# First attention of a thirteen-part model: the queries' convolution by pairs of outputs, with results two steps later

### What is the reference?

```python
B, S, D = 8, 256, 256          # 2048 rows
HK, KD, VEFF = 16, 128, 256    # heads, key width, value width
...
def _causal_group_conv(x, w, b):        # 4 taps, one group a head
    xc = jnp.pad(xc, ((0, 0), (0, 0), (CK - 1, 0)))
    y = lax.conv_general_dilated(xc, w, window_strides=(1,), padding='VALID', feature_group_count=HK, ...)
    return jnp.transpose(y + b[None, :, None], (0, 2, 1))
...
q = jax.nn.silu(_causal_group_conv(hidden_states @ Wq.T, Wq_conv, bq_conv))
k = jax.nn.silu(_causal_group_conv(hidden_states @ Wk.T, Wk_conv, bk_conv))
v = hidden_states @ Wv.T
gate = jax.nn.sigmoid(hidden_states @ Wg.T + bg)
beta = jax.nn.sigmoid(hidden_states @ Wb.T + bb)
def step(St, xs):
    qt, kt, vt, bt, gt = xs
    St = bt[:, :, None, None] * St + kt[..., None] * vt[:, :, None, :]
    ot = jnp.einsum('bhk,bhkv->bhv', qt, St) * gt[..., None]
    return (St, ot)
...
out = out @ Wo.T
```

### Which lines change?

The queries' convolution is done as the keys' was: ScalarE keeps the even inputs in a tile of their own (EV), VectorE makes the differences (DF), GpSimd their low parts, and two outputs share the product of the even inputs with sums of two taps. Every tile and bank of this is now there twice, and keys come ahead of queries on each engine. GpSimd makes sums of taps for queries too. The result of a window is multiplied and added two steps later instead of one (`result(s - 2)`, `add(s - 2)`), between the keys' and queries' products and the values; the scores of the window before move behind the values. VectorE does its scans ahead of the weights' low part.

```diff
-PAIR_COL = HEAD_COLS
-ALL_COLS = HEAD_COLS + 2 * P
+PAIR_COLS = (HEAD_COLS, HEAD_COLS + 2 * P)
+ALL_COLS = HEAD_COLS + 4 * P
 H2 = S // 2
 EVEN, EDGE = 2, (0, 1)
 EDGE_TAPS = ((2, 0), (3, 1))
+KEYS_FIRST = (1, 0)
...
-        QPH = r.put('QPH', [P, 2, CK - 1 + S + 1], F32R)
-        QPL = r.put('QPL', [P, 2, CK - 1 + S + 1], F32R)
-        KEH = r.put('KEH', [P, 3, 2, H2 + 1], F32R)
-        KEL = r.put('KEL', [P, 3, 2, H2 + 1], F32R)
-        DF = r.put('DF', [P, 2, 2, H2])
+        EH = [r.put(n, [P, 3, 2, H2 + 1], F32R) for n in ('QEH', 'KEH')]
+        EL = [r.put(n, [P, 3, 2, H2 + 1], F32R) for n in ('QEL', 'KEL')]
+        EV = [r.put(n, [P, 2, H2]) for n in ('QEV', 'KEV')]
+        DF = [r.put(n, [P, 2, 2, H2]) for n in ('QDF', 'KDF')]
...
-                    for q in range(2):
-                        if q and (s or not first):
-                            pe.wait_ge(post_done, done + s)
+                    for j, q in enumerate(KEYS_FIRST):
+                        if s or not first:
+                            pe.wait_ge(both_kept, done * 2 + (2 * s - 1 + j))
                         for k in range(KC):
                             last = mm3(bank[q][:, :], weights(hh, PRE_COLS[q][k]), xt(k, n * W, W), k == 0, k == KC - 1)
                         last.then_inc(pre_done, 1)
-                    if s or not first:
-                        scores(s - 1, done)
+                    if s >= 2 or not first:
+                        result(s - 2, done)
                     if n == 0:
                         pe.wait_ge(m_ready, heads + (hh + 1))
                     else:
@@ -1726,42 +1726,37 @@
                             last = mm3(bank[4 + t // 2][:, (t % 2) * D:(t % 2 + 1) * D], xt(k, n * W + t * P, P),
                                        (MH[:, k, :], ML[:, k, :]), k == 0, k == KC - 1)
                     last.then_inc(v_done, 1)
-                    pe.wait_ge(pre_ready, done * 2 + (2 * s + 1))
-                    for c in range(CK):
-                        last = mm3(bank[2][:, :].rearrange('p (b t) -> p b t', b=2), weights(hh, CONV_COLS[0] + c * P),
-                                   (QPH[:, :, c:c + S], QPL[:, :, c:c + S]), c == 0, c == CK - 1)
-                    last.then_inc(conv_done, 1)
-
-                    def moved(part, c):
-                        return KEH[:, part, :, 1 - c:1 - c + H2], KEL[:, part, :, 1 - c:1 - c + H2]
-
-                    pe.wait_ge(pre_ready, done * 2 + (2 * s + 2))
-                    for c in range(2):
-                        last = mm3(bank[1][:, 0:S].rearrange('p (b j) -> p b j', b=2), weights(hh, PAIR_COL + (1 - c) * P),
-                                   moved(EVEN, c), c == 0, c == 1)
-                    last.then_inc(conv_done, 1)
-                    pe.wait_ge(d_lo, done + (s + 1))
-                    for part in EDGE:
+                    if s or not first:
+                        scores(s - 1, done)
+
+                    def moved(q, part, c):
+                        return EH[q][:, part, :, 1 - c:1 - c + H2], EL[q][:, part, :, 1 - c:1 - c + H2]
+
+                    for j, q in enumerate(KEYS_FIRST):
+                        pe.wait_ge(pre_ready, done * 2 + (2 * s + j + 1))
                         for c in range(2):
-                            last = mm3(bank[3][:, part * S:(part + 1) * S].rearrange('p (b j) -> p b j', b=2),
-                                       weights(hh, CONV_COLS[1] + EDGE_TAPS[part][c] * P), moved(part, c), c == 0, c == 1)
-                    last.then_inc(conv_done, 1)
-                    if s or not first:
-                        result(s - 1, done)
+                            last = mm3(bank[q][:, 0:S].rearrange('p (b j) -> p b j', b=2), weights(hh, PAIR_COLS[q] + (1 - c) * P),
+                                       moved(q, EVEN, c), c == 0, c == 1)
+                        last.then_inc(conv_done, 1)
+                        pe.wait_ge(d_lo, done * 2 + (2 * s + j + 1))
+                        if s or not first:
+                            pe.wait_ge(post_done, done * 2 + (2 * s - 1 + j))
+                        for part in EDGE:
+                            for c in range(2):
+                                last = mm3(bank[2 + q][:, part * S:(part + 1) * S].rearrange('p (b j) -> p b j', b=2),
+                                           weights(hh, CONV_COLS[q] + EDGE_TAPS[part][c] * P), moved(q, part, c), c == 0, c == 1)
+                        last.then_inc(conv_done, 1)
 
...
+            result(HK * NW - 2, 0)
             scores(HK * NW - 1, 0)
             result(HK * NW - 1, 0)
...
-
-        def evens():
-
-            return QS[:, 0:S].rearrange('p (b j) -> p b j', b=2)
 
...
-                    act.wait_ge(pre_done, done * 2 + (2 * s + 1))
-                    nc.scalar.activation(QPH[:, :, CK - 1:CK - 1 + S], bank[0][:, :].rearrange('p (b t) -> p b t', b=2),
-                                         ACT.Copy).then_inc(pre_hi, 1)
-                    act.wait_ge(pre_done, done * 2 + (2 * s + 2))
-                    nc.scalar.activation(evens(), halves(bank[1][:, :])[:, 0], ACT.Copy).then_inc(pre_hi, 1)
-                    act.wait_ge(pre_hi, done * 3 + (3 * s + 2))
-                    nc.scalar.activation(KEH[:, EVEN, :, 1:1 + H2], evens(), ACT.Copy).then_inc(pre_hi, 1)
-                    act.wait_ge(d_done, done + (s + 1))
-                    nc.scalar.activation(KEH[:, 0:2, :, 1:1 + H2], DF[:, :, :, :], ACT.Copy).then_inc(d_hi, 1)
+                    for j, q in enumerate(KEYS_FIRST):
+                        act.wait_ge(pre_done, done * 2 + (2 * s + j + 1))
+                        nc.scalar.activation(EV[q][:, :, :], halves(bank[q][:, :])[:, 0], ACT.Copy).then_inc(pre_hi, 1)
+                        act.wait_ge(pre_hi, done * 4 + (4 * s + 2 * j + 1))
+                        nc.scalar.activation(EH[q][:, EVEN, :, 1:1 + H2], EV[q][:, :, :], ACT.Copy).then_inc(pre_hi, 1)
+                    for j, q in enumerate(KEYS_FIRST):
+                        act.wait_ge(d_done, done * 2 + (2 * s + j + 1))
+                        nc.scalar.activation(EH[q][:, 0:2, :, 1:1 + H2], DF[q][:, :, :, :], ACT.Copy).then_inc(d_hi, 1)
                     for q in PIECES_AT[n]:
                         act.wait_ge(raw_in[q], at(nc.scalar, i, 32, 16 * (st.pieces // PIECES + hh + 2)))
                         nc.scalar.activation(HWH[:, 1 - hh, q * PIECE:(q + 1) * PIECE], RAW[:, q, 0:PIECE],
                                              ACT.Copy).then_inc(w_hi, 1)
-                    if s or not first:
-                        scores_hi(s - 1, done)
                     act.wait_ge(v_done, done + (s + 1))
                     for o in range(2):
                         nc.scalar.activation(VH[:, s % 2, 2 * o:2 * o + 2, :],
                                              bank[4 + o][:, :].rearrange('p (t d) -> p t d', t=2), ACT.Copy).then_inc(v_hi, 1)
+                    for j, q in enumerate(KEYS_FIRST):
+                        act.wait_ge(d_lo, done * 2 + (2 * s + j + 1))
+                        act.wait_ge(conv_done, done * 4 + (4 * s + 2 * j + 1))
+                        act.wait_ge(pre_ready, done * 2 + (2 * s + j + 1))
+                        nc.scalar.activation(DF[q][:, 0, :, :], bank[q][:, 0:S].rearrange('p (b j) -> p b j', b=2),
+                                             ACT.Copy).then_inc(both_kept, 1)
+                        if j == 0 and (s or not first):
+                            scores_hi(s - 1, done)
                     act.wait_ge(bias_in, heads + (hh + 1))
-                    act.wait_ge(conv_done, done * 3 + (3 * s + 1))
-                    act.wait_ge(pre_ready, done * 2 + (2 * s + 2))
-                    nc.scalar.activation(QS[:, :], bank[2][:, :], ACT.Silu, bias=HBIAS[:, hh, 0:1]).then_inc(silu_done, 1)
-                    act.wait_ge(d_lo, done + (s + 1))
-                    act.wait_ge(conv_done, done * 3 + (3 * s + 2))
-                    nc.scalar.activation(DF[:, 0, :, :], bank[1][:, 0:S].rearrange('p (b j) -> p b j', b=2), ACT.Copy).then_inc(both_kept, 1)
-                    act.wait_ge(post_done, done + (s + 1))
+                    act.wait_ge(post_done, done * 2 + (2 * s + 1))
                     nc.scalar.activation(KS[:, :], KS[:, :], ACT.Silu, bias=HBIAS[:, hh, 1:2]).then_inc(silu_done, 1)
+                    act.wait_ge(silu_done, done * 2 + (2 * s + 1))
+                    nc.scalar.activation(KH[:, :], KS[:, :], ACT.Copy).then_inc(qk_hi, 1)
+                    act.wait_ge(post_done, done * 2 + (2 * s + 2))
+                    nc.scalar.activation(QS[:, :], QS[:, :], ACT.Silu, bias=HBIAS[:, hh, 0:1]).then_inc(silu_done, 1)
                     act.wait_ge(qg_done, done + (s + 1))
                     nc.scalar.activation(QH[:, :], QG[:, :], ACT.Copy).then_inc(qk_hi, 1)
-                    act.wait_ge(silu_done, done * 2 + (2 * s + 2))
-                    nc.scalar.activation(KH[:, :], KS[:, :], ACT.Copy).then_inc(qk_hi, 1)
 
...
```

(83 more changed lines are left out.)

### What does the profiler show before the change?

The page is one execution under the profiler, slowest core; times in us unless marked ns, Lnnn a source line. Parts: engine busy times, 40 slices in busy tenths (PEclk is TensorE's granted clock), DMA queues, the critical chain, the costliest instruction groups (busy, mean ns, idle before and its releaser), DMA issues.

```text
span 3366.8 us, 59479 instructions
## 1 busy us (share of the span) xinstructions
PE 2920.9 (87%) x20634; PEld 2562.5 (76%) x20634; DVE 2185.4 (65%) x5574; ACT 1437.2 (43%) x3043; POOL 1529.8 (45%) x1494
## 2 busy tenths in 40 slices
PE   8979999999999989796698886859997767977698
PEld 6859989889898878695587775747776756966597
DVE  6756666666666667765735666658886755664755
ACT  3245554545555433343524333435554334433342
POOL 2333443444444323545504344558887454440633
PEclk9989999999999999897799997959998878988899
DMA  2021212121121210233002242610002252330333
GB/s 71 1 73 49 69 53 62 53 59 56 53 69 47 71 38 1 81 112 91 19 18 81 74 124 76 158 54 2 2 2 70 82 154 75 112 97 19 94 93 106
DMA packets 129130, 220.88 MB, mean 66 GB/s; under 512 B 18609, under 2 KB 68145, under 8 KB 128881
## 3 DMA queue, kind: packets, MB, share of 16 engines
q1 hardware_dynamic: 95026, 147.47, 14.4%
q0 software_dynamic: 21216, 57.96, 6.7%
q10 hardware_dynamic: 12672, 12.58, 1.1%
HBM read 170.23 MB, written 47.72 MB: 65 GB/s over the span
## 4 chain that ended last, share of the span: by engine, by line
PE 57%; DVE 17%; issue 10%; POOL 6%; ACT 6%; DMA 3%; POOLq 0%; SPq 0%; DVEq 0%; ACTq 0%
PE bank L514 15%; PE bank L515 14%; PE bank L516 14%; PE bank L2305 3%; PE bank L2321 2%; POOL HWL L1931 2%; PE bank L1203 2%; PE bank L654 2%; DMA MXG<-dxn,IDX 1%; POOL YG L1633 1%; DMA YG<-dyo,POSI 1%; PE bank L1225 1%; POOL KL L1962 1%; DVE DEC L1847 1%; DVE X L1053 1%
## 5 line engine op out<-in xcount | busy, mean ns | idle before, releaser
L1623 POOL DMA_INDIRECT MXG<-dxn,IDX x250 | 236.7, 947 | 323.9 <-PE bank L1203 189.0
L1633 POOL DMA_INDIRECT YG<-dyo,POSI x192 | 186.4, 971 | 183.7 <-DMA dyo<-YS 111.0
L2482 POOL TENSOR_SCALAR SX<-SX,MN 128x256 f32<-128x256 f32 x256 | 233.1, 926 | 57.4 <-DVE MN L2406 57.3
L1615 POOL TENSOR_TENSOR MWL<-RAW,MWH 128x608 fp32r<-128x608 f32 (+2 forms) x118 | 179.9, 1532 | 95.7 <-ACT MWH L1306 89.4
L1962 POOL TENSOR_TENSOR QL<-QG,QH 128x512 fp32r<-128x512 f32 x64 | 83.0, 1297 | 248.6 <-ACT QH L1817 248.6
L2406 DVE CUSTOM_DVE_ANT_0 SX<-bank,FMASK 128x128 f32<-128x128 f32 (+1 forms) x512 | 155.9, 350 | 51.6 <-PE bank L2296 51.5
L1025 POOL TENSOR_TENSOR HL<-HID,HH 128x512 fp32r<-128x512 f32 x56 | 72.3, 1292 | 224.0 <-ACT HH L992 223.6
L514 PE MATMUL bank<-MWH,GH 128*128 x500 | 172.3, 345 | 0.0
L1328 ACT ACTIVATE GH<-bank 128x256 fp32r<-128x256 f32 x250 | 95.8, 384 | 171.0 <-PE bank L1203 170.1
L1931 POOL TENSOR_TENSOR HWL<-RAW,HWH 128x640 fp32r<-128x640 f32 x68 | 113.3, 1676 | 120.1 <-DVE DEC L1848 119.9
L514 PE MATMUL bank<-MWH,SHH 128*128 128x256 f32 x352 | 109.4, 311 | 67.3 <-DVE SHL L1488 48.5
(11 more groups left out here) (450 smaller groups left out, 11206.4 us busy)
## 6 DMA issues: line engine op xcount, KB each, us to landing
dyo<-YS SPq DMA_DIRECT2D x250, 128.0 KB
RAW<-in_wheads SPq DMA_DIRECT2D x68, 320.0 KB, 5.9
RAW<-in_eL SPq DMA_DIRECT2D x64, 304.0 KB, 2.9
BB<-dgates SPq DMA_DIRECT2D x68, 256.0 KB, 3.6
GB<-dgates SPq DMA_DIRECT2D x68, 256.0 KB, 4.3
dxn<-XN ACTq DMA_DIRECT2D x16, 512.0 KB, 4.7
RAW<-in_eL SPq DMA_DIRECT2D x32, 256.0 KB, 2.8
RAW<-in_sL SPq DMA_DIRECT2D x18, 384.0 KB, 3.1
```

Of the source, the lines that this page charges most:

```text
L1615: nc.gpsimd.tensor_tensor(MWL[:, at_:at_ + cols], RAW[:, n % RAW_SLOTS, 0:cols], f32(MWH[:, at_:at_ + cols]), ALU.subtract).then_inc(w_rea ...
L1623: nc.gpsimd.indirect_dma_start(MXG[:, n % XGS, :], None, dxn, bass.IndirectOffsetOnAxis(ap=IDX[:, b:b + 1], axis=0)).then_inc(x_in[n % XGS ...
L1633: nc.gpsimd.indirect_dma_start(YG[:, i % YGS, :], None, dyo[0:m.blocks * P, :], bass.IndirectOffsetOnAxis(ap=POSI[:, c * NT + t:c * NT + t ...
L2482: nc.gpsimd.tensor_scalar(part, part, MN[:, n % RING2, 1:2], None, ALU.subtract).then_inc(s_less1, 1)
```

### How long did it take before?

| | |
|---|---|
| time, median of 3 | 3360.73 us (3355.31 to 3364.11) |
| the profiled execution: own time, span | 3368.62 us, 3366.8 us |
| TensorE matmul busy | 2920.9 us, 87% of the span |
| VectorE busy | 2185.4 us, 65% |
| ScalarE busy | 1437.2 us, 43% |
| GpSimd busy | 1529.8 us, 45% |
| granted TensorE clock, mean | 0.926 |
| the steps of the first attention | from about 219 to 1168 us of the span |

### What happened to the run time?

The kernel now needs 0.61% more time.

The changed kernel takes 3382.49 us (median, 3372.97 to 3387.57) against 3360.89 us before. The ratio is 1.0061, with a 95% interval of 1.0050 to 1.0073: about 21 us slower, where 3329 us had been forecast.

The account below looks back on a forecast made before the run. TensorE was taken as the limit, busy 118.52 of 120 us. 42 us saved - 11 for GpSimd + 2 to 4 given back - 2 at the start = about 32 us, so 3329 us, range 3313 to 3353.

Parts of the forecast that it names:

- TensorE as the limit, and 0.66 us of columns less in a step: First attention's 64 steps: TensorE, busy 118.52 of 120 us, sets the end; queries' matmuls save 0.66 us each step, 42 us.
- No engine replaces TensorE: Per step, VectorE about 10.9 us, ScalarE 8.7 and GpSimd 7.9 after the added work, all below TensorE's 14.1.
- 0.7 us more of waiting for GpSimd in each of 16 heads, 11 us: First step of each head: tap sums now twice delay GpSimd's low parts; TensorE waits 0.7 us more, 11 us in all.
- Another sum of taps at the start, 2 us: At the start, one more tap sum may cost 2 us.
- The strongest way to the other side: Addition behind both differences; evens 1 us later make TensorE wait 0.9 us every step, 58 us, about 3385 us; slower 0.07.
- the ring through VectorE and ScalarE: Each step's chain of differences, addition, scores, weighting, scans, sums, activations, next evens: about 13.4 us, under TensorE's 14.1.

### Why was the prediction wrong?

**The main cause.** The change takes about 41 us of columns from TensorE, but it makes TensorE wait longer in the first step of each head, and most of these waits are paid a second time through the clock. There TensorE stands still for about 2.3 us in the mean (from 722.1 to 724.3 us in the head shown) until GpSimd has the low part of the gated queries, without which it can't start the scores. Within 2 us behind 12 of 15 such waits the clock falls from 2.4 to 1.2 GHz for a while, and matmuls of 256 columns start 0.21 us apart instead of 0.12. An account of the stage can be made from the distances between matmul starts, above the normal 0.12 us (256 columns) and 0.23 us (512). The changed kernel has 43 us of waits at the scores, 21 us more of slow matmuls than before, 10 us at the start of pairs and 6 us of waits for the low part of M (the head's product of value and output weights). Against them stand the 41 us of columns and the 20 us that the kernel before waited at the scores: 80 - 61 = 19 us lost, where the stage grew by 18 us (938.0 to 956.3 us from VectorE's first product of queries and gates to its last) and the kernel by 21.

A kernel with the same convolution by pairs and two moves confirms it. VectorE adds a result ahead of the queries' differences, and ScalarE rounds the values ahead of the next head's weights. It took 3349.0 us against 3360.2 before (ratio 0.9961, 0.9948 to 0.9973). Its waits at the scores are 24 us instead of 43, about 1.4 us each and none of the 15 followed by a lower clock, and the clock's shortfall over 280 to 1120 us (the windows' shortfalls from 1.00, times 120 us) fell from 20.4 to 2.4 us. Its waits for the low part of M rose by 9 us and did not undo this. So the loss hung on where TensorE waits and how long at a time, and not on the convolution by pairs.

**TensorE as the limit, and 0.66 us of columns less in a step: right.** The new matmuls do start 0.12 us apart at full clock, and the step in which nothing is waited for went from 14.69 to 13.49 us. That is more than 0.66 us, because the short wait at the scores, 0.2 to 0.3 us, went as well.

**No engine replaces TensorE: right by busy time, and of no use.** GpSimd has 64 of 120 us of work and VectorE 85. The loss came from one step in four, which a busy time over all steps doesn't show.

**0.7 us more of waiting for GpSimd in each of 16 heads, 11 us: the step that failed.** The place was right and the size three times too small: the waits for the queries' low part last about 2.3 us each, where the wait before was 0.2 to 0.3 us. Three things were left out. The two sums of taps took 5.5 us and not 5.2. They start only behind VectorE's scans, and the scans were late: the new order puts the low parts of the values ahead of them, and these waited because ScalarE now stood 2.6 us for the next head's weights before it took the values (some 0.6 us of this delayed them). And TensorE, with fewer columns, was at the scores sooner.

**The clock: left out.** Every window of the kernel before had a granted clock of 1.00, and the forecast took that for given, so the lower clock stood in the sum at nothing where it cost about 20 us. The waits at the scores in the kernel before were 0.2 to 0.3 us. The page "TensorE: Matmul & The Clock Gate" of the Trainium skill, section "Wait — 56ns, not 53.3ns?", has matmuls start N ÷ 1.2 GHz apart at the lower clock, an estimate of 213 ns for 256 columns; the trace agrees with 0.21 us. With waits of 1.4 us instead of 2.0 us at the same matmul the clock stayed at 1.00 in most windows. The length of a wait doesn't decide it alone: with the two sums of taps in two steps TensorE waited as long at the scores in all (43 us), in single waits of up to 2.5 us, and only 5 of 15 were followed by the lower clock. No run held all else fixed and changed only the length of the wait, so it is not shown where the limit lies.

**Another sum of taps at the start, 2 us: about right, and not where the time went.** VectorE's first product of queries and gates came 2.3 us later (231.06 instead of 228.75 us).

**The start of a pair: not foreseen.** TensorE's loop body grew from 792 to 840 matmuls, each with its own weight load. The kernel before fetched no instructions from 460 to 1160 us, the changed one 51 packets of 16 KB, and at each jump back TensorE stood still some 1.4 to 1.9 us. With the loop written out the gap went, and the kernel took 3375.2 us (1.0054, 1.0037 to 1.0071; the changed kernel has 1.0061, 1.0050 to 1.0073, so that a gain is not clear of noise). The page "Runtime: NRT & Kernel Launch" of the Trainium skill, section "Instruction fetch mechanics", says that "branching breaks sequential prefetch" and that the target's page must then be fetched if it isn't at hand; the trace agrees, with 1.62 us from the last matmul's start to the next one's at such a jump, and an instruction packet in that gap.

**The strongest way to the other side: right in direction, wrong in place and cause.** It was that the addition would hold TensorE 0.9 us in every step, to 3385 us. The time came within 3 us of that by luck, on another path: waits for the addition came to only some 2 us in the changed kernel. It was the next chain in line, though. With the sums of taps in two steps the waits for the queries' low part ended and 32 us of waits for the addition took their place, so that only 10 us came back (3372.0 us). The forecast had added up the ring through VectorE and ScalarE, 13.4 us, for the ordinary step. Around the first step of a head the trace has more on it: M's high and low part, the wait for the weights, and a product of queries and gates that takes 1.27 us beside GpSimd instead of 0.69.

**The order alone.** With keys first and results two steps later, but the queries' convolution as it was, the kernel took 3359.25 us (0.9999, 0.9990 to 1.0009). The reordering neither gained nor lost: 18 us of waits for the addition stand where 11 us for the keys' low part stood.

### What carries over to other kernels?

Where one engine is near 99% busy, add up each chain for the step that carries extra work (here the first of a head), not for the mean step, and do it for every chain that ends at the same matmul: removing the longest one alone gave back 10 us of 21, and another took its place. An in-order engine that waits for a transfer should do so behind the work that others need, not ahead of it; this was tried only together with an earlier addition, and the two gave 33 us. Waits of TensorE of 2 us and more can bring a lower clock with them: here 43 us of waits brought some 20 us of slow matmuls, half as much again. And look after any growth of a loop body whether instruction packets appear in the page where there were none.

### What did the runs show of the hardware?

A product of two SBUF tiles on VectorE (QG, the queries times their gates, 128x512) took 0.69 us by itself and 1.27 us where it began while GpSimd was well inside a two-input operation. In the kernel with the addition sooner (GpSimd and VectorE, timeline):

```profile
698.66 0.74 POOL L1925 TENSOR_TENSOR HWH<-RAW 128x256 fp32r<-128x256 f32 x1
...
700.83 0.69 DVE L1908 TENSOR_TENSOR QG<-QS,GB 128x512 f32<-128x512 f32 x1 [1.53 <-ACT QS L1813]
...
700.88 1.24 POOL L1925 TENSOR_TENSOR HWH<-RAW 128x256 fp32r<-128x256 f32 x1
```

```profile
714.86 1.29 POOL L1965 TENSOR_TENSOR KL<-KS,KH 128x512 fp32r<-128x512 f32 x1 [0.72 <-ACT KH L1811]
...
715.43 1.27 DVE L1908 TENSOR_TENSOR QG<-QS,GB 128x512 f32<-128x512 f32 x1 [1.48 <-ACT QS L1813]
```

The later of the two reads as waiting for the earlier: at 715.43 VectorE's takes 1.27 us behind KL, and at 700.88 it is GpSimd's that takes 1.24 us where the same operation took 0.74 at 698.66. In the changed kernel 23 of the 64 products took over 1 us, and every one of them began during such an operation of GpSimd. The page "GPSIMD Engine Reference" of the Trainium skill, section "Specifications", names contention with VectorE instructions of two SBUF inputs, and these rows agree. GpSimd's added work so lengthened VectorE's ring as well as its own.
